# A transformer block kernel: q/k/v weight split, first conditioning third, issuing queues and norm steps changed

**Profile.** One profiled execution on the slowest core, in us unless ns is written; L12 is line 12 of the kernel. 1 busy time (PEld: TensorE's weight loads), 2 busy tenths in 40 slices (PEclk: granted clock), 3 DMA queues, 4 the chain that ended last, 5 costly groups with the idle time before them and its releaser, 6 DMA issues.

```text
span 559.3 us, 10582 instructions; the slowest of 8 cores (549.2 to 559.3 us)
## 1 busy us (share of the span) xinstructions
PE 438.8 (78%) x3776; PEld 367.3 (66%) x3776; DVE 280.6 (50%) x530; ACT 194.9 (35%) x407; POOL 74.9 (13%) x69
## 2 busy tenths in 40 slices
PE   3591606770996887738898887999999999999997
PEld 3491405550784776627776666888777888788875
DVE  0228746551465766466489655536456356113411
ACT  1019624420553556326443445122453213002100
POOL 5210002230010514140470100000000000000000
PEclk9996657686797899958999989999999999999999
DMA  7878510399326546934462002520000000000000
GB/s 149 190 222 209 160 63 20 94 252 205 76 49 159 155 134 150 237 85 107 134 213 59 27 2 54 140 64 2 2 1 23 23 1 1 1 25 21 1 22 21
DMA packets 44153, 49.67 MB, mean 89 GB/s; under 512 B 21523, under 2 KB 31267, under 8 KB 43238
## 3 DMA queue, kind: packets, MB, share of 16 engines
q1 hardware_dynamic: 43910, 48.97, 33.6%
q0 software_dynamic: 192, 0.02, 0.3%
HBM read 39.26 MB, written 9.44 MB: 87 GB/s over the span
## 4 chain that ended last, share of the span: by engine, by line
PE 46%; DVE 14%; DMA 10%; SPq 10%; issue 8%; ACT 7%; POOL 2%; DVEq 1%; ACTq 0%; POOLq 0%
PE ps L1119 16%; PE ps L1104 15%; DMA qk_by_features<-qk_out 6%; PE ps L1016 4%; PE ps L1087 3%; SPq L427 2%; SPq L475 2%; DMA shared<-qk_by_features 2%; DMA bias_f<-L_cond_fc_b 2%; PE ps L932 2%; SPq L439 2%; DVE negmax L850 2%; PE ps L1050 2%; ACT probs L699 1%; DVE shared L908 1%
## 5 line engine op out<-in xcount | busy, mean ns | idle before, releaser
L1119 PE MATMUL ps<-w_q,shared 128*128 128x288 f16 x864 | 112.3, 288 | 0.0
L1119 PEld LDWEIGHTS ps<-w_q,shared 128*128 128x128 f16 x864 | 85.1, 99 | 21.3
L1016 PE MATMUL ps<-ln_h,w_q 128*128 128x256 f16 x324 | 52.6, 320 | 42.2 <-DVE w_q L797 30.1
L1016 PEld LDWEIGHTS ps<-ln_h,w_q 128*128 128x128 f16 x324 | 36.4, 114 | 53.7 <-issue 45.4
L1104 PE MATMUL ps<-ln_h,w_h 128*128 128x256 f16 x360 | 51.1, 273 | 2.2 <-DVE tok L885 2.2
L730 ACT ACTIVATE gelu<-ps 128x512 f32<-128x512 f32 x36 | 21.3, 595 | 81.1 <-PE ps L1104 80.0
L1104 PE MATMUL ps<-ln_h,w_l 128*128 128x256 f16 x288 | 43.2, 273 | 0.0
L1104 PE MATMUL ps<-ln_l,w_h 128*128 128x256 f16 x288 | 43.2, 273 | 0.0
L572 POOL TENSOR_TENSOR rstd<-mv,epsilon 128x2 f32<-128x2 f32 x8 | 3.4, 429 | 278.2 <-DVE mv L742 278.2
L1104 PEld LDWEIGHTS ps<-ln_h,w_h 128*128 128x128 f16 x360 | 35.1, 98 | 6.9 <-issue 2.7
L639 ACT ACTIVATE ln_h<-ps,mods 128x256 f16<-128x256 f32 x40 | 21.3, 578 | 52.2 <-PE ps L932 39.5
(11 more groups left out here) (154 smaller groups left out, 790.2 us busy)
## 6 DMA issues: line engine op xcount, KB each, us to landing
stage<-L_cond_fc_w SPq DMA_DIRECT2D x14, 576.0 KB, 5.0
shared<-qk_by_features SPq DMA_DIRECT2D x24, 288.0 KB
w_l<-L_cond_ada_w SPq DMA_DIRECT2D x8, 576.0 KB, 20.1
tok<-x SPq DMA_DIRECT2D x16, 288.0 KB, 6.1
qk_by_features<-qk_out SPq DMA_DIRECT2D x36, 128.0 KB, 3.2
shared<-L_cond_qkv_w SPq DMA_DIRECT2D x12, 288.0 KB, 9.6
stage<-L_cond_ada_w SPq DMA_DIRECT2D x4, 576.0 KB, 14.7
v_by_heads<-v_out SPq DMA_DIRECT2D x8, 288.0 KB, 7.3
```

The source lines that it names most:

```text
L1016: last = pe.matmul(ps[:, fill_bank(step, a, b), 0:QT], wa[:, b * P:(b + 1) * P], xa, start=(i == 0), stop=(i == PASSES - 1))
L1119: last = pe.matmul(ps[:, bank, 0:HALF], ga[:, m, u * P:(u + 1) * P], wa[:, m, cols], start=(m == 0 and i == 0), stop=False)
```

**Timings so far.**

| what | value |
|---|---|
| time, three runs | 557.62 us median (557.57 to 560.46) |
| profiled execution: its own time | 560.86 us |
| profiled execution: its span, core 7, the slowest | 559.3 us |
| spans of the 8 cores | 549.2 to 559.3 us |
| mean granted clock, core 7 | 0.908 |
| busy, core 7: PE, DVE, ACT, POOL | 438.8, 280.6, 194.9, 74.9 us |

**Reference program.**

```python
ada = jax.nn.silu(c) @ ada_w + ada_b
shift_msa, scale_msa, gate_msa, shift_mlp, scale_mlp, gate_mlp = jnp.split(ada, 6, axis=1)
x = x + gate_msa[:, None, :] * _attention(_modulate(_layernorm(x), shift_msa, scale_msa), qkv_w, qkv_b, proj_w, proj_b)
x = x + gate_mlp[:, None, :] * _mlp(_modulate(_layernorm(x), shift_mlp, scale_mlp), fc1_w, fc1_b, fc2_w, fc2_b)
```

**Patch.** The split of parts q and k still turns (head, feature) into (feature, head), but both operands are now walked feature first, so the f16 results are written to consecutive addresses and the f32 source is read with a stride of 36 elements; before, the source was read in order and the results were written with a stride of 16. The first third of the conditioning product (shift and scale of the first norm) was accumulated on TensorE as five sets of 24 one-column matmuls; now VectorE multiplies and adds the five row blocks into one (step A), and TensorE makes one set of 24. The first chunk's modulation stands behind the five pieces of part q, and the pieces of k and v are spread over the first eight units. ScalarE's queue issues the first conditioning third, GpSimd's queue the bias rows and the later weight pieces, SyncE's the rest. The normalization itself goes from VectorE to ScalarE as x * rstd + (-mean * rstd), with one more GpSimd and one more ScalarE step before it, and the norm steps of chunks 1 to 3 stand at units 5, 12 and 26 where they stood at 7, 18 and 29.

```diff
+NORM_FROM = (None, 5, 12, 26)
...
+        early = {"P": ("X", 3), "L": ("W", 2), "N": ("W", 2)}.get(step)
+        if early and b == 0 and not must and n - last_use.get(early[0], -9) < early[1]:
+            return
...
-    put(("Y", 0, 0), ("W", 0, 0), ("L", 0, 0), ("L", 0, 1), ("L", 0, 2))
-    put(("B", 0, 0), ("le", 0, 0), ("B", 0, 1), ("le", 0, 1), ("B", 0, 2), ("le", 0, 2), ("B", 0, 3), ("B", 0, 4))
-
+    put(("Y", 0, 0), ("A", 0, 0), ("W", 0, 0), ("L", 0, 0), ("L", 0, 1), ("L", 0, 2))
+    put(("B", 0, 0), ("A", 1, 0), ("B", 0, 1), ("B", 0, 2), ("A", 2, 0), ("B", 0, 3), ("B", 0, 4), ("A", 3, 0), ("A", 4, 0))
+    put(("le", 0, 0), ("le", 0, 1), ("le", 0, 2))
+
+    splits = {0: [(1, 0), (1, 1)], 1: [(1, 2), (1, 3)], 2: [(1, 4)], 3: [(2, 0)], 4: [(2, 1)], 5: [(2, 2)], 6: [(2, 3)], 7: [(2, 4)]}
     job_slots = {5: (0,), 6: (1,), 7: (5,), 8: (2,), 9: (6,), 10: (3,), 11: (7,), 12: (4,), 13: (8,), 14: (9,), 17: (10,), 19: (11,), 21: (12,),
                  27: (13,), 29: (14,), 31: (15,), 33: (16,), 36: (17,), 38: (18,), 41: (19,), 43: (20,), 46: (21,), 48: (22,)}
-    job_slots[first_m[0]] = (23, 24)
-    job_slots.update({first_m[0] + 2 + k: (25 + k,) for k in range(JOBS - 25)})
+    job_slots[first_m[0]] = (23,)
+    job_slots.update({first_m[0] + 1 + k: (24 + k,) for k in range(JOBS - 24)})
...
-        if n < 2 * KC:
-            put(("B", 1 + n // KC, n % KC))
+        for part, c in splits.get(n, ()):
+            put(("B", part, c))
         for c in range(1, NQ):
-            if n == 5 + 11 * (c - 1):
+            if n == NORM_FROM[c] - 2:
                 put(("Y", c, 0))
-            if n == 7 + 11 * (c - 1):
+            if n == NORM_FROM[c]:
                 put(("W", c, 0))
                 turns += [("L", c, k) for k in range(3)]
+                last_use["W"] = n
...
-            return cols.rearrange("p (h d) -> p h d", h=HEADS) if by_head else cols.rearrange("p (d h) -> p h d", h=HEADS)
+            return cols.rearrange("p (h d) -> p d h", h=HEADS) if by_head else cols.rearrange("p (d h) -> p d h", h=HEADS)
...
+        def load_job(engine, j):
+            earlier = [i for i in range(j) if ROOMS[i] == ROOMS[j]]
+            if earlier and earlier[-1] < ADA_JOBS:
+                ada_done(engine, earlier[-1])
+            elif earlier:
+                weights_done(engine, earlier[-1], earlier[-1] + 1)
+            elif ROOMS[j][0] == "A":
+                engine.wait_ge(ada_first, KC)
+            elif ROOMS[j][0] == "G":
+                engine.wait_ge(wq_low, 3 * KC)
+            elif ROOMS[j][0] == "R":
+                engine.wait_ge(u_mm, NQ * QK_TILES)
+                engine.wait_ge(v_mm, 2 * NT)
+            for rows, src in jobs[j][0]:
+                engine.dma_start(job_room(j, rows), src).then_inc(job_in[j], 16)
...
+            for t in range(TQ):
+                load_x(t)
...
+                load_job(sp, j)
...
+                pool.tensor_tensor(centre[:, two], mv[:, two, 0], rstd[:, two], ALU.mult).then_inc(centre_done, 1)
+                pool.wait_ge(centre_done, n + 1)
...
+            deviations(0)
...
+                    bias_to(3, w1_l[:, KF, :], REM, fc1_bias_in)
+                if step == "l":
+                    load_job(pool, a)
...
+            for c in range(KF):
+                act.dma_start(ada_stage[:, c, :], ada_w[c * P:(c + 1) * P, 0:MSA]).then_inc(ada_in[c], 16)
+            act.dma_start(ada_stage[0:REM, KF, :], ada_w[KF * P:D, 0:MSA]).then_inc(ada_in[KF], 16)
+            act.dma_start(ada_stage[REM:REM + 1, KF, :], ada_b[0:MSA].rearrange("(a n) -> a n", a=1)).then_inc(ada_in[KF], 16)
...
+            def normalize(n, dst, src, done):
+                act.wait_ge(centre_done, n + 1)
+                two = slice(TQ * n, TQ * n + TQ)
+                act.activation(minus[:, two], centre[:, two], ACT.Copy, scale=-1.0).then_inc(minus_done, 1)
+                act.wait_ge(minus_done, n + 1)
+                for u in range(TQ):
+                    t = TQ * n + u
+                    last = act.activation(dst[:, u, :], src[:, u, :], ACT.Identity, bias=minus[:, t:t + 1], scale=rstd[:, t:t + 1])
+                last.then_inc(done, 1)
...
+                if step == "A":
+                    r = slice(0, P if a < KF else REM + 1)
+                    total, room = ada_sum[r, 2 * JOB:3 * JOB], ada_stage[r, a, :]
+                    if a == 0:
+                        dve.wait_ge(silu_done, 1)
+                    dve.wait_ge(ada_in[a], 16 if a < KF else 32)
+                    if a == 0:
+                        dve.tensor_scalar(total, room, silu_c[r, a:a + 1], None, ALU.mult).then_inc(ada_first, 1)
+                    else:
+                        dve.wait_ge(ada_first, a)
+                        dve.scalar_tensor_tensor(out=total, in0=room, scalar=silu_c[r, a:a + 1], in1=total,
+                                                 op0=ALU.mult, op1=ALU.add).then_inc(ada_first, 1)
...
+                        dve.wait_ge(columns_mm, 1)
...
-            pe.wait_ge(silu_done, 1)
-            for c in range(KC):
-                r = slice(0, P if c < KF else REM + 1)
-                pe.wait_ge(ada_in[c], 16 if c < KF else 32)
-                columns(ps[:, BANK_O, :], ada_stage[r, c, :], silu_c[r, c:c + 1], c, c == KC - 1).then_inc(ada_acc, 1)
+            pe.wait_ge(consts_set, ROWS_CLEAR - 3)
+            pe.wait_ge(ada_first, KC)
+            columns(ps[:, BANK_O, :], ada_sum[:, 2 * JOB:3 * JOB], ones[:, 0:1]).then_inc(columns_mm, 1)
```

More of the change, by code:

```diff
@@ L105, in take_turn @@
                 return
-            last_use[bank], turn_banks[step, a, b] = n, bank
+            last_use[bank], last_use[step], turn_banks[step, a, b] = n, n, bank
             put((step, a, b), (step.lower() + "e", a, b))
@@ L160, in order_of_work @@
                     turns += [("w", t // TQ, 0)] + [("N", t // TQ, k) for k in range(3)]
-        if n < 2 * KC:
-            put(("B", 1 + n // KC, n % KC))
+        for part, c in splits.get(n, ()):
+            put(("B", part, c))
         for c in range(1, NQ):
-            if n == 5 + 11 * (c - 1):
+            if n == NORM_FROM[c] - 2:
                 put(("Y", c, 0))
-            if n == 7 + 11 * (c - 1):
+            if n == NORM_FROM[c]:
                 put(("W", c, 0))
                 turns += [("L", c, k) for k in range(3)]
+                last_use["W"] = n
         for j in job_slots.get(n, ()):
             job(j, n)
-        if n == 15:
+        if n == 16:
             turns += [("G", k, 0) for k in range(3)]
@@ L243, in block_kernel @@
         ada_stage = w1_l[:, :, :].rearrange("p c n -> p (c n)").bitcast(F32).rearrange("p (c n) -> p c n", c=KC)
-        ada_sum = w1_h[:, :, :].rearrange("p c n -> p (c n)").bitcast(F32)[:, 0:2 * JOB]
+        ada_sum = w1_h[:, :, :].rearrange("p c n -> p (c n)").bitcast(F32)[:, 0:3 * JOB]
         stage = sb("stage", [P, 2, JOB], F32)
@@ L262, in block_kernel @@
         mv = sb("mv", [P, 2 * NT, 2], F32)
-        rstd = sb("rstd", [P, 2 * NT], F32)
+        rstd, centre = sb("rstd", [P, 2 * NT], F32), sb("centre", [P, 2 * NT], F32)
+        minus = sb("minus", [P, 2 * NT], F32)
         negmax = sb("negmax", [P, 2, 4], F32)
@@ L276, in block_kernel @@
         ps = ctx.enter_context(nc.psum_tensor("ps", [P, 8, 512], F32))
-        consts_set, cond_in, silu_done, ada_acc, mods_set = (sem(n) for n in ("consts_set", "cond_in", "silu_done", "ada_acc", "mods_set"))
+        consts_set, cond_in, silu_done, ada_first, columns_mm, mods_set = (
+            sem(n) for n in ("consts_set", "cond_in", "silu_done", "ada_first", "columns_mm", "mods_set"))
         ada_in = [sem(f"ada_in{c}") for c in range(KC)]
@@ L288, in block_kernel @@
         xres_in = [sem(f"xres_in{t}") for t in range(NT)]
-        stats_done, mean_done, eps_done, rstd_done, ln1_norm, ln2_norm = (
-            sem(n) for n in ("stats_done", "mean_done", "eps_done", "rstd_done", "ln1_norm", "ln2_norm"))
+        stats_done, mean_done, eps_done, rstd_done, centre_done, minus_done, ln1_norm, ln2_norm = (
+            sem(n) for n in ("stats_done", "mean_done", "eps_done", "rstd_done", "centre_done", "minus_done", "ln1_norm", "ln2_norm"))
         turn_mm, turn_high, turn_part, turn_low = (sem(n) for n in ("turn_mm", "turn_high", "turn_part", "turn_low"))
@@ L446, in _ @@
                     sp.dma_start(wq_stage[r, KF, cols], qkv_w[KF * P:D, cols]).then_inc(wq_in[n][KF], 16)
[L447 to L454, removed]
             for t in range(TQ, 3 * TQ):
@@ L459, in load_residual @@
                 sp.dma_start(tok[:, x1_slot(t), :], x_rows[:, t, :]).then_inc(xres_in[t], 16)
[L461 to L475, removed]
             for j in range(7):
-                load_job(j)
-            bias_to(1, wp_l[:, KF, :], REM, proj_bias_in)
-            bias_to(2, bias_rows, 0, fc2_bias_in)
+                load_job(sp, j)
             def load_masks(c):
@@ L529, in _ @@
                         load_residual(2 * a - 1)
```

(42 more changed lines are left out.)

**Estimate beforehand.** The prediction took TensorE to bound the kernel from about 150 us on, with the change acting on its waits before that; 15 + 17 - 7 = 25 us, with a warmer clock 28, gave 530 us, range 514 to 546.

**Outcome.** Change in run time: -3.1%.

| | before | after |
|---|---|---|
| time, median of four runs | 557.63 us | 543.46 us |
| range of the runs | 557.57 to 560.46 us | 538.58 to 571.05 us |
| ratio, 95% interval | | 0.969 (0.9615 to 0.9765) |
| profiled execution: its own time | 560.86 us | 545.03 us |
| its span, slowest core | 559.3 us, core 7 | 543.5 us, core 0 |

The median of 543.46 us counts one run of 571.05 us, in which the cores of one die had a lower clock and which the ratio leaves out; 0.969 of 557.63 us is 540.3 us. The changed kernel is faster, by 3.1%. 530 us was predicted, within 514 to 546.

What follows compares the result with a forecast made beforehand.

Steps and rivals of the forecast that it cites:

- First step: Before the first q tile: conditioning columns ready near 36 us, tile starting near 44, 15 us gained.
- Second step: Splits of q and k: strided reads nearly free, so ten splits save 1.9 us each on ScalarE and VectorE.
- The rival in which strided reads cost what strided writes do: Splits on ScalarE and VectorE: only the earlier conditioning columns remain as gain, near 545 us; no chance of its own.
- Third step: TensorE's split wait before the fifth tile (14.7 us) and first value unit's wait (4.1) nearly vanish: 17 us gained.
- Fourth step: First S: longer wait for q and k from DRAM costs 5 us; normalization handoffs and GpSimd-queued weight pieces perhaps 2.
- the prediction's case for a slower kernel: Attention and MLP stages: GpSimd's weight pieces late in every unit, over 30 us of new waits, 563 us; chance slower 0.03.
- Fifth step: Whole kernel: a warmer clock adds a little, some 3 us, raising the gain from 25 to 28 us.
- the second large term: The 17 us expected from TensorE's second wait on the splits and the first value unit's wait nearly vanishing.

**Why the prediction's direction was right and its gain too large.**

**The main cause.** The gain of 3.1% (interval 0.9615 to 0.9765) comes from where the pieces of k and v (the row blocks of these weights that are split into f16) stand in the list of steps. ScalarE works through its list in order, and its copy of the fourth q/k tile, into the buffer of the first, waits until the first tile's store has landed in DRAM, by 76.9 us before and 75.7 after. Before, the last k piece and all v pieces stood behind that wait, and with them TensorE's fifth tile, the first value unit and the first S. Now the last k piece stands at unit 2 and a first v piece at unit 3, ahead of it, and TensorE first stops for the store before its seventh tile. The kernel before with only these places and the split's walking order (f16 results written in order) changed took 539.54 us (0.9647); with the walking order alone 555.32 us (0.9931); with the walking order and all the rest of the new order but not these places 549.99 us (0.9835). So the rest of the new order is worth 1.0% without the places and nothing beside them: walk and whole new order took 539.87 us (0.9651). That kernel has none of the other parts of the change, which are the two further issuing queues, the sums on VectorE and the norm on ScalarE, and it is no slower than the changed kernel (0.969): together they gave nothing that shows. The k and the v pieces were moved together in every run, so the share of each is open.

**First step, 15 us from an earlier first q tile: failed.** The prediction had the columns ready near 36 us and the first q tile at 44. They were ready at 51.1 and the tile started at 58.0 us (59.3 before), so this term measured 1.3 us. It assumed that "the conditioning sums follow the transfers" and that the q splits are done by then. The sums followed VectorE's list, in which they stand behind the statistics of x (tiles landed at 22.3 and 28.3 us) and between the splits. With the sums put first they ended at 23.0 us, the q splits, now the limit, at 41.4, and the tile started at 48.1 us. Even this brought nothing by itself: that kernel took 540.44 us (0.9671), and TensorE's wait on the fourth copy grew from 6.7 to 16.8 us. The term was wrong twice, in its size and in being on the path that sets the end: behind it the store of the first tile holds the fourth copy.

**Second step, 1.9 us saved per split, as strided reads are nearly free: mis-sized.** A split fell from 2.6 to 1.2 us, so it saved 1.4 us, and the strided read is not free (0.7 us where both sides are in order). The page "SBUF — State Buffer" of the Trainium skill, in its note on 16-byte cachelines in the section on the DMA port swizzle, says that each access that crosses to a new line pays a penalty. The direction agrees with 1.2 against 0.7 us for a read stride of 144 bytes; no run here varies the stride. The rival in which strided reads cost what strided writes do, with 545 us, did not come true (1.2 against 2.6 us), although its time lies nearer to the measured 540.3 us than the forecast's 530.

**Third step, 17 us from the second wait and the value wait: size about right, reason wrong.** The first value unit came 20.0 us earlier (105.1 to 85.1), of which the first tile explains 1.3. Of the other 18.7, TensorE's waits make 15.6: 14.7, 4.4 and 4.1 us before, 6.7 and 0.9 after. The prediction put this down to shorter splits. With short splits alone the wait for the k split did not shrink but grew, from 14.7 to 18.6 us, and the first value unit came at 101.7. That the size came out near 17 is luck: what brought it was the new places of the pieces, which the prediction does not price; with short splits and these places the first value unit came at 85.7 us. Reading the waits table, which names the split of w_q as what ended the wait, hid the store two handoffs back; ScalarE's own timeline had it, with 5.87 us of waiting for the store right before the last k piece.

**Fourth step, 5 us given back at the first S and 2 us to handoffs: too large here.** The wait for q and k fell from 14.3 to 11.1 us, and of the 20.0 us won at the first value unit 19.3 were left at the first S, so 0.7 were given back. The effect itself exists: with the sums first and the early loads behind the first stores, the first value unit came at 70.5 us and this wait grew to 16.9. The handoffs were not measured alone. The norm on ScalarE, with its further handoffs, may have cost something: with it back on VectorE the kernel took 536.82 us, but its interval (0.9582 to 0.9625) just overlaps the changed kernel's. Late weight pieces from GpSimd's queue, the prediction's case for a slower kernel, did not show.

**Fifth step, some 3 us for a warmer clock: about right.** Between the first q tile and the first value unit TensorE's busy time fell from 22.6 to 19.4 us with as many matmuls (134 and 135), at a mean granted clock of 0.65 before and 0.87 after. From the first q tile to the last group of fc2 matmuls it fell by 2.6 us, from 410.3 to 407.7, and the idle time by 19.7.

**Put at nothing: the moved norm steps.** On core 7 the stretch from the first S (attention scores) to the first M (MLP) fell from 131.1 to 121.4 us, that from the first M to the last S went from 151.6 to 150.6, and that from the last S to the last D (fc2) grew from 131.9 to 138.3. TensorE's wait of 7.5 us for the second norm, which stood in the first stretch, is gone, and the transposes of the third chunk's second norm, at 383.7 to 394.1 us before with the last S at 423.4, start at 392.7 to 410.6 with the last S at 393.4. With the walk and the pieces alone, where the norm steps stay, the first stretch is 129.7 us and the other two are 280.5 together, in all 410.2 against the changed kernel's 410.3: the moved norm steps changed where the time lies and not its sum. Both are 4.3 us less than the 414.6 of before; what took these away was not separated.

**The sum.** 15 + 17 - 7 + 3 = 28 us was predicted; 17.3 us were measured (0.969 of 557.63 us). On core 7, 1.3 + 18.7 us came by the first value unit, 19.3 us were left at the first S, and 23.6 at the last D. Core 7 overstates the gain, as it was the slowest of the eight before; between the medians of the eight spans lie 16.8 us (552.8 and 536.0), and between the slowest cores 15.8, as core 0 had a lower clock in the execution after (last section). The time lies inside the forecast range because the range is 32 us wide and the second large term was met for another reason; of the first, 15 us, nearly nothing came.

**What to carry to other kernels.**

When an engine works through one ordered list, look at what stands behind each of its waits on a transfer: a piece of work that another engine needs soon belongs ahead of it, and here that was worth more than halving the work itself. Follow a wait back past the instruction that ended it, to what that instruction had waited for. Before adding up gains that lie one behind the other, look for an event that does not move, here the first store's landing. In eight kernels the fourth copy waited for it until 72.5 to 76.9 us, while the first q tile started anywhere from 48.1 to 59.3, so most of what was won before it was lost at it. It moved, to 57.8 us, only when the transfers issued ahead of the store were put behind.

**What the runs showed of the hardware.**

A copy from f32 to f16 took 0.7 us for 128x576 in order, 1.2 us with the f32 source read at a stride of 144 bytes, and 2.6 us with the results written at a stride of 32 bytes, on ScalarE and VectorE alike.

The changed kernel, with three issuing queues, was not faster than the one with nearly all transfers on one queue and the same order (0.969 against 0.9651; the two also differ in the sums and the norm). The section "Issuing engines are not separate DMA queues" of the page "DMA: Bandwidth & Descriptors" of the Trainium skill says that transfers started by different engines run on the same 16 DMA engines and interleave. The equal times agree with this, though no run changes the queues alone. What counted was the order in one queue: the first q/k store, issued at 62.2 us behind x tiles and weight pieces, had landed 13.5 us later; issued at 49.8 us, with two x tiles and five of the pieces behind it, it had landed 8 us later.

Cores with the same program and nearly the same work were granted different clocks. In the profiled execution of the changed kernel, core 0 and then core 2, in two stretches of the attention stage (each row: its length, then busy time of PE, PEld, DVE, ACT and POOL with the number of instructions, then clock, DMA share and GB/s):

```profile
121.90:172.50 50.60, 48.03 (x385) 38.87 (x386) 27.11 (x64) 28.25 (x73) 6.21 (x8) 0.75 0.45 109
172.50:252.00 79.50, 67.34 (x557) 53.31 (x554) 45.81 (x104) 41.49 (x103) 36.56 (x26) 0.76 0.52 138
```

```profile
121.90:172.50 50.60, 43.13 (x417) 35.68 (x416) 32.31 (x76) 27.23 (x73) 11.44 (x11) 0.97 0.51 130
172.50:252.00 79.50, 64.77 (x624) 54.05 (x622) 49.00 (x99) 46.13 (x106) 38.91 (x27) 0.96 0.57 165
```

A mean of 0.75 lies between the two levels, 1.2 and 2.4 GHz. In these 130.1 us core 0's TensorE was busy for 115.4 us with 942 matmuls, core 2's for 107.9 us with 1041, and core 0's stretch from the first S to the first M took 130.1 us where core 2's took 120.7. Core 1 had 0.75 and 0.77 in them. The cause of the lower clock was not found; core 0 is the slowest core of this execution.
